# The transposes of normalised rows one item later in the fourth graph pass of a GNN, LSTM and expert kernel

**Profile.** How to read it: one execution, slowest core, us unless ns; L and a number is a source line. 1 busy time by engine, 2 the same in 40 slices (tenths; PEclk the granted TensorE clock), 3 DMA queues, 4 the chain that set the end, 5 groups by cost and what they waited for, 6 DMA issues and landing times. The chain is left out here.

```text
span 5677.1 us, 72356 instructions
## 1 busy us (share of the span) xinstructions
PE 4211.4 (74%) x20150; PEld 3409.3 (60%) x20150; DVE 2669.0 (47%) x6797; ACT 1570.9 (28%) x3386; POOL 3368.5 (59%) x3423
## 2 busy tenths in 40 slices
PE   3534556869998899777777599986377777775598
PEld 2423445658886777556666599984244555554487
DVE  7623443433332322254544322226587777776444
ACT  1002332224443333232323243333211111112243
POOL 4777777767776777665555211103577777772555
PEclk8767888989999999889999799997687777777699
DMA  7822224556665666566666307202655555554355
GB/s 274 268 81 62 74 74 138 156 187 181 187 185 158 209 205 206 174 206 180 177 181 180 112 0 205 78 4 69 184 143 142 140 141 142 141 142 131 96 93 87
DMA packets 523909, 822.39 MB, mean 145 GB/s; under 512 B 92040, under 2 KB 428367, under 8 KB 520055
## 3 DMA queue, kind: packets, MB, share of 16 engines
q0 software_dynamic: 158784, 367.62, 25.0%
q1 hardware_dynamic: 269235, 331.42, 19.4%
q10 hardware_dynamic: 95588, 120.03, 6.4%
HBM read 658.73 MB, written 198.82 MB: 151 GB/s over the span
## 5 line engine op out<-in xcount | busy, mean ns | idle before, releaser
L517 POOL DMA_INDIRECT acc<-table,ids x1296 | 1276.3, 985 | 644.1 <-issue 384.4
L1070 PE MATMUL s_part<-both_halves,s_ring 128*128 128x512 f32 x4704 | 1137.9, 399 | 315.8 <-ACT s_ring L619 315.8
L1070 PEld LDWEIGHTS s_part<-both_halves,s_ring 128*128 128x128 f32 x4704 | 889.2, 191 | 507.3 <-issue 294.7
L1054 PE MATMUL s_part<-acc 128*128 128x257 f32 x3456 | 910.1, 414 | 174.6 <-DMA acc<-table,ids 88.3
L1951 POOL DMA_INDIRECT at_rows<-h_t,ids x832 | 815.1, 980 | 260.9 <-issue 248.9
L1054 PEld LDWEIGHTS s_part<-acc 128*128 128x128 f32 x3456 | 704.6, 209 | 305.9 <-DMA acc<-table,ids 103.8
L619 ACT ACTIVATE s_ring<-acc 128x896 fp32r<-128x896 bf16 x672 | 616.2, 946 | 555.0 <-DMA acc<-counted 288.4
L2356 PE MATMUL at_part<-at_rows,at_onehot 128*128 128x264 f32 x1664 | 591.5, 484 | 4.0 <-DVE at_onehot L2173 4.0
L517 POOL DMA_INDIRECT acc<-xn_d,ids x432 | 433.0, 1002 | 142.0 <-issue 131.0
L526 POOL DMA_INDIRECT counted<-acc,s_place x416 | 419.8, 1009 | 131.5 <-issue 126.5
L1549 POOL COPY acc<-h 128x125 f32 x160 | 66.7, 417 | 577.9 <-DVE h L1577 577.9
(11 more groups left out here) (418 smaller groups left out, 6222.7 us busy)
## 6 DMA issues: line engine op xcount, KB each, us to landing
acc<-counted SPq DMA_DIRECT2D x672, 224.0 KB, 3.7
xs_d<-blank SPq DMA_DIRECT2D x38, 1032.0 KB
counted<-in_x ACTq DMA_DIRECT2D x24, 1568.0 KB, 9.6
table<-acc ACTq DMA_DIRECT2D x214, 128.0 KB, 3.2
acc<-table,ids POOLq DMA_INDIRECT x1299, 3.6
both_halves<-table SPq DMA_DIRECT2D x21, 896.0 KB, 12.9
ex_x<-xs_d SPq DMA_DIRECT2D x60, 258.0 KB, 3.4
at_rows<-h_t,ids POOLq DMA_INDIRECT x832, 2.9
```

The source lines that it names most:

```text
L517: pool.indirect_dma_start(rows[:, j % R, k, 0:D], None, table[0:NP_, :], bass.IndirectOffsetOnAxis(cst["ids"][:, t:t + 1], 0)).then_inc(ro ...
L1054: ins = pe.matmul(part[i % 4][:, 0:D + 1], onehot[:, k % OG, t, :], rows[:, k % R, t, 0:D + 1], start=False, stop=(t == JT - 1))
L1070: ins = pe.matmul(part[i % 4][:], chunk(n)[:, b * P:(b + 1) * P].bitcast(F32R), both[:, c * BG + b].bitcast(F32R), start=(c == 0 and b == ...
```

**Starting point.**

| | us |
|---|---|
| median of 3 runs | 5686.68 |
| lowest and highest | 5677.6 and 5691.96 |
| the profiled execution | 5678.76 |
| its span in the profile | 5677.1 |
| PE busy in the span | 4211.4 (74%) |
| POOL busy | 3368.5 (59%) |
| DVE busy | 2669.0 (47%) |
| ACT busy | 1570.9 (28%) |

**Computes.**

```
x = x + hypergraph_conv_net(layernorm(x), edges)   # two convolutions
x = x + lstm_block(layernorm(x))                   # 16 x 512 LSTM scan
x = x + graph_attention(layernorm(x), edges)       # 8 heads
x = x + expert_ffn(layernorm(x))                   # top 2 of 6
```

```
edge_feat = b_inv * segment_sum(xw[src], he)
out       = d_inv * segment_sum(edge_feat[he], src) + b
```

**Change tried.** The constant `LAG` is 3 in the fourth pass and stays 2 in the others. PE turns, and ACT copies, the row of three items back; the turned row is stored four items after its own, where it was three. The loops run one step further to empty the pipeline. Nothing else is different: the same instructions are issued, in another order.

```diff
+        LAG = 3 if kind == "last" else 2
@@ ACT, store_due
-                if kind == "last" and 3 <= i < NI + 3:
-                    store_turned(i - 3)
+                if kind == "last" and 4 <= i < NI + 4:
+                    store_turned(i - 4)
@@ ACT, main loop
-            for i in range(NI + max(behind, 3)):
+            for i in range(NI + (4 if kind == "last" else 3)):
@@
-                if turns and 2 <= i < NI + 2:
-                    copy_turned(i - 2)
+                if turns and LAG <= i < NI + LAG:
+                    copy_turned(i - LAG)
@@ PE, make_and_turn
-                if turns and 2 <= i < NI + 2:
-                    turn(i - 2, narrow)
+                if turns and LAG <= i < NI + LAG:
+                    turn(i - LAG, narrow)
```

**Forecast.** PE, asking too soon for DVE's row, was taken to bound the fourth pass. 23 rounds x (29.24 - 20.7) = 196.4, plus 1.0 at head and tail, gave 197.4 us less: 5489, range 5464 to 5545.

**Effect.** The edit saved 3.7% of the run time.

The changed kernel takes 5475.47 us (median of 4 runs, 5469.55 to 5479.7), the kernel before 5687.14 in the same comparison: a ratio of 0.9629, 95% interval 0.9612 to 0.9646, 211.7 us less. A second comparison gave 5476.57 against 5687.1, ratio 0.9632 (0.9619 to 0.9646). The forecast was 197.4 us less and 5489; the range, 5464 to 5545, holds the result.

A forecast was written before the change was run, and what follows sets the result against it.

The forecast's parts named there:

- PE's wait at the transposes goes: Fourth pass: with turns an item later, PE's 169.4 us of waits for DVE's normalised row disappear.
- The clock comes back: Fourth pass: the slow matmuls behind PE's waits go, granted clock 0.98 or more where it was 0.92.
- 20.7 us a round: Fourth pass, each D, G, G round: POOL's 20.5 us plus 0.2 for ACT overruns, down from 29.24.
- ACT's cover of 0.7 us: D item: ACT widens the fourth chunk by 13.0 us, PE wants it at 13.7; each us past costs one.
- my own sign that ACT's chain was mis-sized: Stated sign of being wrong: PE waiting in the D item for ACT's widening (L619).
- Rival B: ACT's chain of three turned-store landings decides from 5.3 us each; at 6 us, 22.6 a round; 5531 us, chance 0.16.
- Register loads: no charge: ACT's node-row load overruns its cover by 1.6 us once in four rounds, 0.4 a round, under POOL's 20.5: nothing added.
- Head: Start of the fourth pass: the third item no longer waits for row 0, 4.4 us less.
- Tail: End of the fourth pass: 0.7 us less to the last sum, then 4.2 more for another landing and issue.
- DMA share and gathers: Fourth-pass rounds: DMA share rises from 0.62 to 0.88, gather mean about 0.98 us.

The follow-up runs named there:

- turn_at_end: Kernel before the change, but in G items of the fourth pass PE turns after all eight tiles instead of four: 5633.15 us, ratio 0.9927.
- three_node: Changed kernel with three buffers for turned rows and the node rows' register read made before ACT waits for the D item's sum: 5463.82 us, ratio 0.9616.
- three_buffers: Changed kernel with three buffers for turned rows instead of two: 5465.08 us, ratio 0.9628.
- before_spread: Kernel before the change, with the register read for the turned stores moved into a D item of its own: 5662.1 us, ratio 0.9979.
- same_item: Changed kernel, but the turned row is stored in the item that copies it instead of one item later: 5494.0 us, ratio 0.9682.
- same_spread: same_item with the turned stores' register read in a D item of its own and the node rows' read made earlier: 5461.49 us, ratio 0.9627.

**Why the prediction was right, point by point.**

- *PE's wait at the transposes goes.* Right: 142.2 us became 1.3 in the rounds. turn_at_end shows that it was DVE's chain and the moment of asking: in G1 the same 5.4 us from the sum to the transposes, with less of it spent waiting.
- *The clock comes back.* Right: 1.00 in the rounds for 0.92, the later four tiles 1.90 us for 2.94, and 56 of the 195 us of the rounds.
- *20.7 us a round.* The size was right (20.77), the reason half, and so the match to 0.1 us is partly luck. I had POOL at 20.5 with PE waiting for rows, and 0.2 for overruns of ACT. POOL needed 20.4 and PE did not wait for rows; ACT's overruns set the rounds, on PE's own 19.65, and ended 0.4 above POOL's. What makes the luck small is that POOL's floor lies so near: with ACT's two causes out of the way (three_node) the round falls to it, 0.35 us, and no further.
- *ACT's cover of 0.7 us.* The account of this queue was right in kind: the widening of the fourth chunk is where it ran out (15.1 us in 17 waits), and landing grew as forecast (4.4 us median, 4.7 assumed in crowded stretches). But PE waiting there was my own sign that ACT's chain was mis-sized, and it came: the overrun was in most rounds, 0.7 us in the mean, where I had 0.2 in some. The steps that failed were the start of the D item (8.8, really 8.2, for POOL did not hold PE) and the copy of G2's sum (10.9, really 11.7 in the mean). Rival B, a chain of three landings that decides from 5.3 us on, did not come.
- *"Register loads: no charge."* Wrong in its reason. I spread the overrun of the node rows' read, 1.6 us once in four rounds, over the four and found the mean still under POOL's. The rounds of three_buffers after such a read are 21.1 to 23.7 us, and hiding the reads took 0.18 us off the mean. Right was that the later store moves one read out of the way: 10 us of the change's 195 by before_spread, and up to 1.3 us a round between same_item and same_spread, with the node rows' read in it.
- *Head.* 5.4 us less, 4.4 forecast.
- *Tail.* Wrong, in both of its terms. I had 0.7 less from the last D item to the last sum; it was 6.4 less (48.0 us from 54.4), because POOL was further ahead: its last gather began 36.2 us after the last D item's start, against 42.6 in the third pass, which I had taken as the model. PE still waited for rows twice there, 8.9 us. And I had 4.2 more for one landing more after the last sum. Here is that stretch, from the copy of the last sum on (ACT, ACT's queue and SP's, compare):

```profile
2973.54 0.39 ACT L661 ACTIVATE acc<-s_part 128x257 f32<-128x257 f32 x1 [2.33 <-PE s_part L1055]
...
2977.52 0.55 ACTq L610 DMA_DIRECT2D xt_d<-acc  x1
...
2980.11 0.55 ACTq L610 DMA_DIRECT2D xt_d<-acc  x1
...
2983.36 3.69 ACTq L610 DMA_DIRECT2D xt_d<-acc  x2
2990.80 3.48 SPq L1411 DMA_DIRECT2D acc<-xt_d  x5
```

There are four stores now, but the first leaves 4.0 us after the copy, since its row had long been turned, and before the change the first of three left 6.4 us after it, having waited for DVE and PE. From the last sum to the next stage it was 17.3 us after 17.0. The tail was 6.1 us shorter and not 3.5 longer, which with the 1.0 us of the head makes 10.6 of the pass's 206.1 us that the forecast did not have; the rounds, 194.6 for 196.4, take 1.8 back. The other 5 to 6 us between the 206.1 and the medians' 211.7 are not explained; the profiled execution of the changed kernel was the slowest of its four, 4.2 us over their median, and the one before 8.4 us under its own.
- *DMA share and gathers.* 0.85 (0.88 forecast), and 967 ns (980). The 15 ns by which DVE's busy share seemed to lengthen a gather hardly grew (to 18), with DVE busy 0.67 of the rounds. The Trainium skill's page "SBUF — State Buffer" (section "SBUF: two separate sides") has DVE's two-port operations lock GpSimd's descriptor writing out; no gather mean near the 3100 ns that the prediction quotes from there shows in this pass (967).

**What to carry to other kernels.**

When an in-order engine asks in the middle of item i for something whose producer can start only at the end of item i-1, compare the producer's chain (here 5.4 us) with half an item (1.7 us), and put the asking a whole item later if buffers allow it; the loops, buffers and waits stay the same. Then work out the next limit engine by engine, each with its queue in order: the forecast of the round was near because the third pass, with the same loop and without the transposes, showed POOL's floor (19.99 us), even though another engine came to set the round just above it. Look in the queue of the engine that feeds the new bound for rare, long items (here a read of eight positions into registers every fourth round): where they stand matters more than that they exist, and two of them in one place cost what one in each of two does not.

**What the runs showed of the hardware that I had not expected.**

- ACT's read of eight values into registers holds its queue for some 3.5 to 4.5 us (4.03 in the earlier trace rows; 2528.57 to 2533.10 in same_item, where the two stores are otherwise 0.6 apart), and ACT's later instructions wait behind it. The trace has no row for the read itself: it is read from the gap, from the code, and from the runs in which it was moved.
- The indirect gathers' issue cost hardly grew as the DMA engines filled: 967 ns at a share of 0.85 and 255 GB/s over 478 us, 949 at 0.69 in the third pass. It isn't independent of them everywhere: the twelve gathers of 2410 to 2430, beside the table loads at a share of 1.03, had 1503. The turned stores' landing went from 3.6 to 4.4 us.
